# Earlier opening steps, a later token count and a later shared expert in an attention and expert kernel

## The diff under test

The first sequence's statistics are computed before the modulation, its normalisation beside it, and the semaphore of the projection weights is split off from that of the other constants. The second sequence's first 8 `pre` steps go into turn -2 and the rest into the first 28% of turn -1; clears of pages and loads of stacks get other places. The count of chosen tokens on TensorE is placed in the step after the one that makes the mask. The shared expert's 16 steps leave the tail's merge and follow groups 34, 35, 37, ... up to 60; the last group with a single set of banks becomes 62 instead of 30, while 30 (now FIRST) stays the number of groups in the merge. The row arithmetic for the gathers is placed after group 32 instead of 42, and the gathers' wait for the whole shared expert becomes a wait per tile for the first 8 tiles. The arena for weights and rows is split in two halves, so that rows and weights of the first 4 groups are asked for one step before the last value product. The modulation's products use another bank.

```diff
@@ -266,13 +266,13 @@
                 e.dma_start(xr[:, 0:NT, :], x[0].rearrange("(t p) d -> p t d", p=P)).then_inc(s_x, 16),
-                e.dma_start(w_all[:, :], wts).then_inc(s_const, 16),
+                e.dma_start(w_all[:, :], wts).then_inc(s_w, 16),
                 e.dma_start(c_all[:, :], const).then_inc(s_const, 16),
...
                 e.dma_start(rest_rows[:, :, :].rearrange("p w t -> p (w t)"), restb).then_inc(s_const, 16),
-                e.wait_ge(s_const, 96),
+                e.wait_ge(s_const, 80),
                 plain_rows(e, 0),
@@ -286,11 +286,9 @@
                 e.memset(endp[:, 1, :], float(NE)).then_inc(s_set, 1),
-                e.wait_ge(s_const, 96),
-                e.tensor_scalar(rows[:, 0, 1, :], iota_e[0:1, :], float(P), float(P), ALU.mult, ALU.add).then_inc(s_set, 1),
                 e.memset(free_rows[:, :, :], 0.0).then_inc(s_set, 1)]},
-            {"act": lambda e: [e.wait_ge(s_const, 96),
+            {"act": lambda e: [e.wait_ge(s_w, 16),
                                e.activation(sig_c[:, :], col["cT"], ACT.Exp, scale=-1.0).then_inc(s_moda, 1)]},
@@ -316,10 +314,12 @@
                 e.tensor_scalar(mod[:, 1::3, :], mod[:, 1::3, :], 1.0, None, ALU.add).then_inc(s_modd, 1),
-                e.tensor_scalar(bpv[:, :], MA[:, 6 * NB:6 * NB + 1], col["bp"], None, ALU.add).then_inc(s_modd, 1),
+                e.tensor_scalar(bpv[:, :], MB[:, 6 * NB:6 * NB + 1], col["bp"], None, ALU.add).then_inc(s_modd, 1),
                 e.wait_ge(s_modd, 10),
-                e.tensor_scalar(ga_bp[:, :], mod[:, 2, :], bpv[:, 0:1], None, ALU.mult).then_inc(s_modd, 1),
-
+                e.tensor_scalar(ga_bp[:, :], mod[:, 2, :], bpv[:, 0:1], None, ALU.mult).then_inc(s_modd, 1)]},
+            {"dve": lambda e: [
+                e.wait_ge(s_const, 80),
+                e.tensor_scalar(rows[:, 0, 1, :], iota_e[0:1, :], float(P), float(P), ALU.mult, ALU.add).then_inc(s_set, 1),
                 e.tensor_copy(eb_cut[0], eb_row[:, :]).then_inc(s_eb, 1),
@@ -371,7 +371,7 @@
         def first_clears():
-            return [{"sp": lambda e, z=z: [e.wait_ge(s_set, SETDONE), clear(e, z)]} for z in range(Z0)]
+            return [{"sp": lambda e, z=z: [e.wait_ge(s_set, SETDONE - 1), clear(e, z)]} for z in range(Z0)]
@@ -418,14 +418,17 @@
                 if n == 0:
-                    e.wait_ge(s_const, 96)
-                    e.wait_ge(s_modd, MODDONE)
+                    e.wait_ge(s_const, 80)
+                else:
+                    pre_a.wait(e, "v", n - 1)
                 for t in range(NT):
...
                 pre_p.wait(e, "T", n)
+                if n == 0:
+                    e.wait_ge(s_modd, MODDONE)
                 pre_a.done(e.activation(hT[:, :], MA[:, :], ACT.Identity, bias=mcol(0, n), scale=mcol(1, n)), "hT")
@@ -930,7 +933,7 @@
                 steps += [{"dve": lambda e, f=part_, half=half: f(e, half)} for half in range(2)]
-            steps.append({"dve": choose, "pe": count})
+            steps.append({"dve": choose})
@@ -949,7 +952,7 @@
                 D_.done(e.reciprocal(sg_sum[:, :], sg_sum[:, :]), "w5")
-            steps.append({"act": sig, "dve": weigh})
+            steps.append({"pe": count, "act": sig, "dve": weigh})
@@ -1212,7 +1215,7 @@
-        HALF, SHARE = 17, 18
+        HALF, SHARE, AHEAD1 = 17, 18, 8
@@ -1227,14 +1230,22 @@
             if i <= 0:
-                streams.append((first_clears()[(0, 1, 5)[i + 2]:(1, 5, Z0)[i + 2]], 0.2, 0.9))
+                streams.append((first_clears()[(0, 1, 5)[i + 2]:(1, 5, Z0)[i + 2]], (0.6, 0.45, 0.2)[i + 2], 0.9))
                 if i > -2:
...
                 streams.append(([{"sp": lambda e: plain_rows(e, i + 2)}], 0.05, 0.05))
-            if i < NB - 2:
+            if i == -2:
+                streams.append((pre(0)[3:], 0.0, 0.52, 0.6))
+                streams.append((max_loads(0, (0, 1)), 0.54, 0.56))
+                streams.append((pre(1)[:AHEAD1], 0.57, 1.0, 0.6))
+            elif i == -1:
+                streams.append((pre(1)[AHEAD1:], 0.0, 0.28, 0.6))
+                streams.append((max_loads(1, (0,)), 0.86, 0.86))
+                streams.append((max_loads(1, (1,)), 0.98, 0.98))
+            elif i < NB - 2:
                 streams.append((pre(i + 2), 0.02, 0.84, 0.6))
@@ -1258,9 +1269,12 @@
         arena = prob[:, :, :].rearrange("p a b -> p (a b)")
-        w_in = arena[:, 0:DEEP * GRP * WROW].rearrange("p (g j w) -> p g j w", g=DEEP, j=GRP)
-        w_flat = arena[:, 0:DEEP * GRP * WROW].rearrange("p (g w) -> p g w", g=DEEP)
-        x_in = arena[:, DEEP * GRP * WROW:DEEP * GRP * (WROW + D)].rearrange("p (g q c) -> p g q c", g=DEEP, q=GRP)
+        HALFD = DEEP // 2
+        BASE = [UNITS * S * h for h in range(2)]
+        w_flat = [arena[:, BASE[g // HALFD] + g % HALFD * GRP * WROW:][:, 0:GRP * WROW] for g in range(DEEP)]
+        w_in = [w.rearrange("p (j w) -> p j w", j=GRP) for w in w_flat]
+        x_flat = [arena[:, BASE[g // HALFD] + HALFD * GRP * WROW + g % HALFD * GRP * D:][:, 0:GRP * D] for g in range(DEEP)]
+        x_in = [x_.rearrange("p (q c) -> p q c", q=GRP) for x_ in x_flat]
         x_T = [qe[:, i, :, :].rearrange("p h t -> p (h t)").bitcast(F32) for i in range(2)]
@@ -1336,7 +1350,7 @@
         TX = bank[0:2]
-        EARLY, SPREAD = 30, 42
+        FIRST, EARLY, SPREAD = 30, 62, 32
@@ -1498,12 +1512,13 @@
             if n == 0:
-                e.wait_ge(s_shu, NB // 2)
                 e.wait_ge(s_pos, 5)
...
                 i, T = (n * NT + t) % TILES, n * NT + t
+                if T < TILES:
+                    e.wait_ge(s_shu, T + 1)
                 sum_d.wait(e, "sum", T - TILES)
@@ -1537,9 +1552,9 @@
             t = [buf.rearrange("p (n k) -> p n k", k=NT * TOPK).bitcast(I32)
-                 for buf in (rest[:, :], rot_a[:, :], rot_b[:, :])]
+                 for buf in (work[:, 0, :], work[:, 1, :], work[:, 2, :])]
             p_ = pos_all[:, :, :].bitcast(I32)
-            e.wait_ge(s_shd, NB // 2)
+            e.wait_ge(s_gbp, 4)
             e.tensor_scalar(t[0], p_, 9, 9, ALU.logical_shift_right, ALU.logical_shift_left).then_inc(s_pos, 1)
@@ -1550,12 +1565,13 @@
             if name == "sp":
-                e.wait_ge(s_pv, 4 * NB)
-                for k in range(DEEP // 4):
-                    b_load(e, k)
-                e.wait_ge(s_scat, 16 * NT * TOPK * LATE)
-                for G in range(DEEP):
-                    rows_in(e, G)
+                for h in range(2):
+                    e.wait_ge(s_pv, 4 * NB - 1 + h)
+                    if h == 0:
+                        e.wait_ge(s_scat, 16 * NT * TOPK * LATE)
+                    for G in range(HALFD * h, HALFD * (h + 1)):
+                        rows_in(e, G)
+                    b_load(e, h)
                 table_in(e, 0)
@@ -1579,8 +1595,10 @@
             if name in ("pe", "dve", "act"):
-                for G in range(EARLY, NGRP + 3):
+                for G in range(FIRST, NGRP + 3):
                     run(name, e, [b_step(G)])
+                    if G in shared_at:
+                        run(name, e, shared_at[G])
                     if G == SPREAD and name == "dve":
@@ -1599,15 +1617,18 @@
+        shared_at = {}
+        for k, st in enumerate(shared()):
+            shared_at.setdefault(SPREAD + 2 + 7 * k // 4, []).append(st)
+
         def tail():
-            sh = shared()
             return merge((post(NB - 1), 0.0, 0.62, 0.6), (beside(scatters(NB - 2), 0), 0.0, 0.55), (beside(scatters(NB - 1), 15), 0.63, 1.0),
-                         (sh[:-2], 0.04, 0.85), (sh[-2:], 0.86, 0.98),
-                         ([b_step(G) for G in range(EARLY)], 0.02, 1.0, 0.0))
+                         ([b_step(G) for G in range(FIRST)], 0.02, 1.0, 0.0))
...
             def f(e):
-                run(name, e, setup)
+                norm, turned = ({k: f for k, f in pre(0)[2].items() if (k == "dve") == first} for first in (True, False))
+                run(name, e, setup[:2] + pre(0)[:1] + setup[2:4] + [pre(0)[1], norm] + setup[4:6] + [turned] + setup[6:])
                 for i in range(-2, NB + 1):
```

More of the change, by code:

```diff
@@ L223, in build @@
         MX, ST, PV, MA, MB = bank[0:2], bank[2:5], bank[5], bank[6], bank[7]
-        s_const, s_x, s_zero, s_set, s_zfill, s_rest = (
-            sem(n) for n in ("s_const", "s_x", "s_zero", "s_set", "s_zfill", "s_rest"))
+        s_w, s_const, s_x, s_zero, s_set, s_zfill, s_rest = (
+            sem(n) for n in ("s_w", "s_const", "s_x", "s_zero", "s_set", "s_zfill", "s_rest"))
         s_modd, s_modp, s_moda = sem("s_modd"), sem("s_modp"), sem("s_moda")
@@ L301, in build @@
             {"pe": lambda e: [e.wait_ge(s_modd, 3),
-                              [e.matmul(MA[:, j * NB:(j + 1) * NB], col["wmod"][:, j * D:(j + 1) * D], silu_c[:, :],
+                              [e.matmul(MB[:, j * NB:(j + 1) * NB], col["wmod"][:, j * D:(j + 1) * D], silu_c[:, :],
                                         start=True, stop=True) for j in range(6)],
```

(18 more changed lines are left out.)

## The computation

```python
x = L0_attn_x                                   # (16, 512, 128)
mod = (silu(c) @ wmod).reshape(16, 6, 1, -1)    # sa, ca, ga, sb, cb, gb
h = layernorm(x) * (1 + ca) + sa
q, k, v = split(h @ qkv_w.T + qkv_b); q, k = rope(q), rope(k)
a = softmax(causal(q @ k.T / sqrt(8))) @ v      # per head
x = x + ga * (a @ proj_w.T + proj_b)
h = layernorm(x) * (1 + cb) + sb
probs = sigmoid(h @ router_w.T + expert_bias)
top_w, top_idx = top_k(probs, 8); top_w = 2.5 * top_w / (sum(top_w) + 1e-9)
routed = sum over the 8 experts e of top_w[e] * (silu(h @ w_gate[e].T) @ w_down[e].T)
shared = silu(h @ w_gate_shared.T) @ w_down_shared.T
out = x + gb * (routed + shared)
```

## Where the time went without the edit

| what | value |
|---|---|
| median of three executions | 2104.58 us |
| the profiled execution's own time, and its span | 2092.82 us, 2091.0 us |
| busy: TensorE, VectorE, ScalarE, GpSimd | 68%, 57%, 39%, 55% |
| mean granted TensorE clock | 0.798 of full speed |
| 512 gathers, busy in all and each | 508.2 us, 993 ns |
| first gather starts | 1419.58 us |
| DMA busy share, stretches of 25 us from 1250 to 1350 us | 0.67, 0.84, 0.50, 0.80 |
| DMA busy share, 1350 to 1375 and 1375 to 1400 us | 1.01, 0.98 |

### Profiler output for the unedited kernel

One profiled execution on the slowest core, in us unless ns is written; L12 is line 12 of the kernel. 1 busy time (PEld: TensorE's weight loads), 2 busy tenths in 40 slices (PEclk: granted clock), 3 DMA queues, 4 the chain that ended last, 5 costly groups with the idle time before them and its releaser, 6 DMA issues.

```text
span 2091.0 us, 35228 instructions
## 1 busy us (share of the span) xinstructions
PE 1423.1 (68%) x11142; PEld 730.1 (35%) x11142; DVE 1198.4 (57%) x4183; ACT 821.6 (39%) x1761; POOL 1148.2 (55%) x1190
## 2 busy tenths in 40 slices
PE   3667777887877787787788767887666677774000
PEld 1123333333333332333333325565444455552000
DVE  2756877767777777767677635553333333333333
ACT  1045444434444443544444533234444454663000
POOL 1011155546545545654555645416777777777776
PEclk9988877868877877877787868998878888997555
DMA  4596445554655655555564326799999999997221
GB/s 143 165 298 176 140 141 173 169 156 136 184 155 136 182 164 160 140 168 152 144 182 124 102 84 224 243 321 336 294 303 338 324 328 342 387 377 233 59 58 54
DMA packets 296966, 417.81 MB, mean 200 GB/s; under 512 B 46523, under 2 KB 155342, under 8 KB 296654
## 3 DMA queue, kind: packets, MB, share of 16 engines
q1 hardware_dynamic: 234062, 293.86, 46.8%
q0 software_dynamic: 32768, 67.17, 10.2%
q10 hardware_dynamic: 29952, 54.54, 7.1%
HBM read 234.24 MB, written 181.16 MB: 199 GB/s over the span
## 4 chain that ended last, share of the span: by engine, by line
PE 31%; DVE 28%; DMA 14%; SPq 10%; POOL 8%; issue 8%; ACT 2%; ACTq 0%; POOLq 0%; DVEq 0%
DVE shelf L567 11%; POOL vh L1511 7%; PE bank L707 6%; SPq L1391 5%; DMA prob<-pages 5%; DMA results<-v_ext 3%; PE bank L557 3%; PE bank L1419 2%; PE bank L884 2%; PE bank L451 2%; PE bank L1441 2%; PE bank L644 2%; DVE xn L855 2%; PE bank L1461 2%; SPq L1377 1%
## 5 line engine op out<-in xcount | busy, mean ns | idle before, releaser
L781 POOL DMA_INDIRECT pages<-h,pos_s x512 | 498.4, 974 | 353.9 <-PE bank L557 137.5
L1511 POOL DMA_INDIRECT vh<-results,pos_all x512 | 508.2, 993 | 203.0 <-issue 147.3
L567 DVE CUSTOM_DVE_ANT_0 shelf<-bank,cb_all 128x512 bf16<-128x512 f32 (+3 forms) x1024 | 444.0, 484 | 218.5 <-PE bank L557 216.3
L671 ACT ACTIVATE prob<-bank 128x512 f32<-128x512 f32 x640 | 347.0, 595 | 339.1 <-PE bank L656 335.9
L1521 DVE TENSOR_TENSOR vh<-vh,wts_all 128x1024 f32<-128x1024 f32 x64 | 78.6, 1229 | 407.6 <-DMA vh<-results,pos_all 407.6
L557 PE MATMUL bank<-km,qm 64*128 64x512 bf16 (+3 forms) x1024 | 205.8, 354 | 134.4 <-DVE rmax L567 101.8
L707 PE MATMUL bank<-prob,v_ext 128*32 128x512 f32 (+3 forms) x2048 | 244.0, 559 | 5.9 <-issue 3.9
L1419 PE MATMUL bank<-c_all,prob 128*128 128x128 f32 x832 | 156.4, 317 | 131.9 <-DMA prob<-pages 131.1
L644 PE MATMUL bank<-qe,ke 64*128 64x512 bf16 (+3 forms) x1024 | 159.5, 342 | 43.4 <-ACT prob L671 34.2
L1475 ACT ACTIVATE v_ext<-bank 128x256 f32<-128x256 f32 x360 | 121.8, 382 | 155.6 <-PE bank L1461 108.9
L1461 PE MATMUL bank<-prob,ke 64*128 64x128 f32 x1664 | 169.3, 328 | 19.7 <-ACT ke L1449 19.1
(11 more groups left out here) (180 smaller groups left out, 1808.7 us busy)
## 6 DMA issues: line engine op xcount, KB each, us to landing
pages<-free_rows SPq DMA_DIRECT2D x52, 1024.0 KB
prob<-pages SPq DMA_DIRECT2D x208, 256.0 KB
results<-v_ext ACTq DMA_DIRECT2D x208, 256.0 KB
prob<-wexp SPq DMA_DIRECT2D x512, 96.0 KB
prob<-wpack SPq DMA_DIRECT2D x80, 256.0 KB
qm<-q_stacks SPq DMA_DIRECT2D x64, 256.0 KB, 3.8
km<-k_stacks SPq DMA_DIRECT2D x64, 256.0 KB, 4.6
qe<-q_stacks SPq DMA_DIRECT2D x64, 256.0 KB, 4.5
```

The lines of the kernel that those rows point to most:

```text
L567: last = e.tensor_tensor_reduce(out=masked[:, g % 2, c0:c0 + (i + 1) * P], in0=MX[g % 2][:, c0:c0 + (i + 1) * P], in1=mask_w[:, S - (i + 1 ...
L671: e.activation(prob[:, slot, :], ST[g % 3][:, :], ACT.Exp, scale=SCALE).then_inc(s_exa, 1)
L781: e.indirect_dma_start(out=pages, in_=h2[:, t, :], in_offset=None, out_offset=bass.IndirectOffsetOnAxis(ap=pos_s[:, t * TOPK + k:t * TOPK ...
L1511: e.indirect_dma_start(out=y8[:, i, k, :], out_offset=None, in_=results[0:ready * 4 * GRP * P, :], in_offset=bass.IndirectOffsetOnAxis(ap= ...
```

## Measured

New time over old: 0.9554, so faster.

The changed kernel took 2005.81 us (median of ten runs, 1998.38 to 2015.59) against 2101.47 us for the kernel before (ten runs, 2087.54 to 2109.78): ratio 0.9554, 95% interval 0.9523 to 0.9585. The profiled execution has a span of 2007.6 us.

What follows compares the result with a forecast made beforehand. The prediction took the opening's waits, TensorE-VectorE turns and a GpSimd-paced end to set the time. Savings of 5 + 9 + 25 + 12 + 4 = 55 us gave 2050 us, range 2026 to 2078.

Steps and rivals of the forecast that it cites:

- the 25 us for the count: In the turns: counting one step later spares TensorE half of its 52.3 us of waits for the mask, 25 us.
- the 12 us for the shared expert: Before the first gather: moving the shared expert behind group 34, where DMA is the limit, saves 12 us.
- The end runs at GpSimd's pace, and can only start sooner.: From the first gather to the end: the 512 gathers' some 671 us stay unaltered and can only start sooner.
- 5 us for a first normalisation: In the opening: normalisation no longer stands behind all constants and runs beside the modulation, saving 5 us.
- 9 us for the second sequence's projections: In the opening: projections moved into the 14.3 us wait for the first load no longer delay a later load, 9 us.
- 4 us for the earlier first loads: Before the first gather: first rows and weights loaded a product earlier save 4 us.
- A single set of banks up to group 62 costs little: In the groups up to 62: the other two products of a step cover the eviction, so little cost.
- The strongest way to a slower kernel: Count's wait moves to VectorE, groups stay DMA-bound, single banks cost 17 us against 14 us gained: about 2108 us; slower 0.04.

## Afterwards

### Why the change gave 94 us and not 55

The main causes of the measured gain are two. The token count on TensorE, which waits for VectorE's mask, no longer stands ahead of the next turn's products: with that alone put back the kernel took 2049.09 instead of 2005.81 us. And the shared expert no longer stands among the first 30 expert groups, before the first gather: with that alone put back it took 2031.7 us. The earlier opening steps brought turn 0 forward by 14.4 us. By the ratios to the kernel before, the first two are 46 and 28 us (by the medians 43 and 26 us); with the opening's 14 us, read from the traces, that is 88 of 94 us. Two terms of the forecast failed by their size, the 25 us for the count and the 12 us for the shared expert.

- **The end runs at GpSimd's pace, and can only start sooner.** Right. From the first gather to the end the kernel took 671.4 us before and 670.4 us after, and 667.4 to 671.7 us in all the variants. The 82.4 us by which the first gather came sooner are the gain in the two traces (83.4 us, where the medians have 95.7 us).
- **Opening: 5 us for a first normalisation that no longer waits for the constants and the modulation, 9 us for the second sequence's projections in the wait for the first load.** The sum is right, the split is not, and that the two errors cancel is luck. Turn 0 begins at 84.9 instead of 99.3 us, and at 84.7 to 85.2 us in all the variants, which keep this part. The first product for row maxima starts at 41.05 instead of 50.30 us, and TensorE's first transposes of the normalised sequence at 10.31 instead of 20.28 us, so the earlier normalisation gave 9.3 us. From the first such product to turn 0 it was 43.9 instead of 49.0 us, so the projections gave 5.1 us, as much as TensorE had waited for the load that ended just before turn 0. The opening was not taken back by itself.
- **Turns: half of TensorE's 52.3 us of waits for the mask, 25 us.** Right mechanism, term mis-sized: the count was worth 39 to 49 us. The two traces differ by 33.6 us in the turns; with the count put back they took 1069.1 us, against 1020.4 to 1030.2 us in four kernels that have it one step later, 39 to 49 us. The idle time behaved as forecast: TensorE's was 26.4 us shorter than with the count put back, because of the 52 us of waits 27 came back as waits for VectorE. The step that failed is that the forecast counted idle time alone. The same products also took 837.7 us of busy time with the count in the way and 814.6 to 825.2 us one step later, at a granted clock of 0.78 and of 0.80 to 0.81. That the busy time moved with the clock is shown; why the mean clock rose is not settled. It is hardly a chance of one trace: the mean clock over the whole span was 0.777 to 0.798 in the eight runs of the kernel before whose clock is on record and 0.788 to 0.802 in four with the count put back, against 0.800 to 0.814 in twelve of the changed kernel.

  At one seam looked at closely the clock is low in both. With the count back TensorE's last product ended at 569.9 us and the granted clock is 0.50 of full speed (the lower level, 1.2 GHz) from 572 to 578 us and 0.98 from 578 to 580 us. In the changed kernel TensorE had been idle for 1.7 us up to 560.45 us, and it is 0.50 to 0.53 from 561 to 567 us and 1.00 from 567 to 569 us. The page "TensorE: Matmul & The Clock Gate" of the Trainium skill (The HAM clock gate) says that activity gives the full clock and idling takes it away. At this seam the trace agrees: the clock shows 0.50 and 0.98 to 1.00, and the lower level comes after idle time, 3.7 us of it with the count back and 1.7 us in the changed kernel. That 26 us less of idle time lifted the mean is an inference, and no run changed the clock alone.
- **Before the first gather: 12 us for moving the shared expert behind group 34.** Right mechanism, term mis-sized by more than half: it was worth 28 to 31 us. The stretch from group 0 to the first gather fell from 164.5 to 131.3 us, and with the shared expert back it was 159.4 us (162.0 us with two sets of banks). The step that failed is what the move takes away. With the shared expert back, TensorE was busy 12 to 13 us longer in this stretch, which is the size of the forecast, and idle 16 to 18 us longer, which the forecast left out although it had named 20 us of TensorE's waits for VectorE inside the shared expert. TensorE did nothing for the expert groups in these waits, while the DMA engines had room (share 0.82, 268 to 271 GB/s). What stayed ahead of the first gather, about half of the steps, cost little there, as forecast: with the shared expert left out altogether TensorE did 8.7 us less in this stretch, and it took 129.4 us, only 1.9 us less. That DMA transfers set the pace there now is read from these rows, since no run changed the DMA work alone: the three kernels with the shared expert moved or gone ran the stretch at 326 to 334 GB/s and a share of 0.95 to 0.96, where the kernel before moved about as much (43.7 MB against 42.9 MB in the changed kernel) at 265 GB/s.
- **4 us for the earlier first loads.** Not settled, and small: from turn 15 to group 0 it took 92.0 us before and 87.9 to 91.0 us in the five kernels that have the earlier loads, 1 to 4 us less. They were not taken back by themselves.
- **A single set of banks up to group 62 costs little.** Right: with the shared expert in its old place the kernel took 2031.7 us with a single set and 2034.2 us with two. TensorE's waits for ScalarE to empty a bank (L1475) were 16.6 instead of 10.0 us over the whole span, and cost nothing that the time shows.
- **The strongest way to a slower kernel** was that the count's wait only moves to VectorE and the groups stay bound by DMA. The first happened to half of it. In the second the premise was false for most of the stretch: before, the DMA share was 0.50 to 0.84 up to 1350 us, and 0.98 to 1.01 only from there to 1400 us.

The page "DMA: Bandwidth & Descriptors" of the Trainium skill (Specifications) gives about 358 GB/s as the limit of one core to device memory. The mean of the stretch before the first gather, 327 GB/s at a share of 0.95, lies below it, but 25 us of this stretch (1275 to 1300 us) ran at 400 GB/s. So for this kernel on one core the figure is no ceiling, and no run here tells what the ceiling is.

### What to carry to other kernels

A step that waits for another engine holds up everything behind it on its own engine. At the seam of two stages that is the next stage's first products, so place such a step after them: here 15 waits of some 3.5 us each were worth 39 to 49 us. Whether the same waits in the middle of a stage would have cost less was not measured.

Work that has to go somewhere is best put where another resource sets the pace. Here the shared expert, 21 us of TensorE work, cost 28 to 31 us among groups that had DMA to spare; in its new place, leaving it out altogether changed the median by 1 us.

When a saving of TensorE waits is estimated, the granted clock of the stretch has to be looked at beside the idle time, since the busy time moved with it here.

### What the runs showed that was not expected

TensorE's busy time for the same 6,170 or so matmul records of the turns ranged from 814.6 to 837.7 us, and the granted clock of the turns from 0.78 to 0.81. Four kernels whose programs are the same up to turn 15 took 1020.4, 1025.6, 1025.7 and 1030.2 us for the turns, so that a marker in a single trace is good to about 10 us there.
